# A graph-attention and expert kernel: the adjacency strip in two transfers and two signs instructions instead of four

## The diff under test

Each half of a strip is loaded by one transfer of 2 MB, whose rows are 16 KB long, and turned into signs by one instruction over 4096 columns. In the first stage the two signs stand at tiles 2 and 6 of a group, where four stood at tiles 0, 2, 4 and 6. In the rounds one half is done ahead of the softmax's exp and the other half after it, where it was one quarter ahead and three after. The buffers keep their size; the semaphores count halves.

```diff
-        raw = [raw_all[:, q * C:(q + 1) * C] for q in range(Q)]
+        raw = [raw_all[:, h * 2 * C:(h + 1) * 2 * C] for h in range(2)]
...
             def load_strip(t):
-                for q in range(Q):
-
-                    sp.wait_ge(a_sg, t * Q + q + 1)
+                for h in range(2):
+
+                    sp.wait_ge(a_sg, t * 2 + h + 1)
                     sp.nop(nofuse=True)
-                    sp.dma_start(raw[q], adj[bass.ds(t * P, P), q * C:(q + 1) * C]).then_inc(raw_in[q], 16)
+                    sp.dma_start(raw[h], adj[bass.ds(t * P, P), h * 2 * C:(h + 1) * 2 * C]).then_inc(raw_in[h], 16)
...
-            def signs(t, par, q):
-
-                act.wait_ge(raw_in[q], t * 16 + 16)
-                act.wait_ge(pe_fold, t * 2 + q // 2 + 1)
+            def signs(t, par, h):
+
+                act.wait_ge(raw_in[h], t * 16 + 16)
+                act.wait_ge(pe_fold, t * 2 + h + 1)
                 act.nop(nofuse=True)
-                act.activation(sg[par][:, q, :], raw[q], ACT.Sign, bias=minus_half[:, 0:1],
-                               saturate=False).then_inc(a_sg, 1)
+                act.activation(sg[par][:, 2 * h:2 * h + 2, :].rearrange("p q c -> p (q c)"), raw[h], ACT.Sign,
+                               bias=minus_half[:, 0:1], saturate=False).then_inc(a_sg, 1)
 
             def group(g, par, i, behind, ahead):
                 for r in range(GROUP):
                     transposes(g * GROUP + r, r)
-                    if r % 2 == 0:
-                        signs(g, par, r // 2)
+                    if r % 4 == 2:
+                        signs(g, par, r // 4)
...
                 if do.ahead:
                     signs(u + LAG + 1, 1 - par, 1)
-                    signs(u + LAG + 1, 1 - par, 2)
-                    signs(u + LAG + 1, 1 - par, 3)
...
             def fold(t, par, h):
 
-                pe.wait_ge(a_sg, t * Q + 2 * h + 2 + Q)
+                pe.wait_ge(a_sg, t * 2 + h + 1 + 2)
```

More of the change, by code:

```diff
@@ L244, in gat_moe @@
         mean_out = sem("mean_out")
-        raw_in = [sem(f"raw_in{q}") for q in range(Q)]
+        raw_in = [sem(f"raw_in{h}") for h in range(2)]
         a_sg = sem("a_sg")
@@ L667, in _ @@
             act.sem_inc(a_xT, 4)
-            act.sem_inc(a_sg, Q)
+            act.sem_inc(a_sg, 2)
             act.sem_inc(a_h, 2)
@@ L730, in _ @@
                 count_tail(u, u)
-            for q in range(Q):
-                signs(LAG, 0, q)
+            for h in range(2):
+                signs(LAG, 0, h)
             def step(u, par, do):
```

## The program it belongs to

```python
h = layernorm(x)
Wh = h @ W
e = leaky_relu((Wh @ a1)[:, None] + (Wh @ a2)[None, :], 0.2)
e = where(adj > 0, e, MASK_VAL)
x = x + elu(softmax(e, axis=1) @ Wh)
h = layernorm(x)
expert = argmax(h @ router_w.T + router_b)     # one of 32 per token
x = x + relu(relu(h @ W1[expert] + b1[expert]) @ W2[expert] + b2[expert])
```

## Baseline

| | before |
|---|---|
| median of 3 runs | 1319.04 us (1318.51 to 1322.69) |
| profiled execution, time | 1321.83 us |
| profiled execution, span in the trace | 1320.2 us |
| TensorE busy, share of the span | 68% |
| VectorE busy | 67% |
| ScalarE busy | 55% |
| GpSimd busy | 47% |
| signs, 128x2048 | 256 instructions, 499.1 us, 1991 ns each |
| adjacency transfers | 256 of 1024 KB |
| mean granted TensorE clock | 0.822 |

### Its profile

The page is one execution under the profiler, slowest core; times in us unless marked ns, Lnnn a source line. Parts: engine busy times, 40 slices in busy tenths (PEclk is TensorE's granted clock), DMA queues, the critical chain, the costliest instruction groups (busy, mean ns, idle before and its releaser), DMA issues.

```text
span 1320.2 us, 24956 instructions
## 1 busy us (share of the span) xinstructions
PE 903.8 (68%) x3974; PEld 578.7 (44%) x4012; DVE 886.1 (67%) x4331; ACT 730.7 (55%) x1275; POOL 626.6 (47%) x637
## 2 busy tenths in 40 slices
PE   3878837677677776677666777766777565377884
PEld 2545524444344444444443444444444454265553
DVE  6767637777777767777677777777776656444442
ACT  2757747665666665666656666556664111045553
POOL 4111144555455554555545555545555565145553
PEclk9999968778877778778788777778878666589998
DMA  6999979999988999889898888998885555043442
GB/s 236 338 340 348 358 271 371 348 327 340 336 326 326 329 331 334 336 321 336 328 347 335 314 337 325 328 331 337 323 332 161 140 140 143 13 128 118 145 131 75
DMA packets 112557, 365.74 MB, mean 277 GB/s; under 512 B 29270, under 2 KB 64047, under 8 KB 79745
## 3 DMA queue, kind: packets, MB, share of 16 engines
q1 hardware_dynamic: 84066, 305.18, 64.1%
q0 software_dynamic: 27712, 60.06, 13.7%
q10 hardware_dynamic: 736, 0.05, 0.0%
HBM read 352.06 MB, written 32.05 MB: 291 GB/s over the span
## 4 chain that ended last, share of the span: by engine, by line
PE 27%; issue 22%; DVE 19%; DMA 13%; POOL 7%; another core or an unknown queue 4%; ACT 3%; DVEq 2%; SPq 1%; ACTq 0%; POOLq 0%
DMA G_all<-wh_table,idx 9%; PE psF L1463 8%; POOL G_all L581 6%; PE psO L1525 5%; PE psO L1639 3%; PE psW L1452 2%; ACT sg L687 2%; ACT xT L679 2%; PE psW L1495 1%; DMA regions<-x,posu 1%; DVE xn L1121 1%; DVE top_word L855 1%; PE psW L1511 1%; DVE lidx L1136 1%
## 5 line engine op out<-in xcount | busy, mean ns | idle before, releaser
L687 ACT ACTIVATE sg<-raw_all,minus_half 128x2048 fp8e4<-128x2048 int32 x256 | 499.1, 1991 | 0.0
L581 POOL DMA_INDIRECT G_all<-wh_table,idx x384 | 408.5, 1064 | 137.9 <-issue 128.3
L1463 PE MATMUL psF<-sg,fold_w 128*128 128x512 fp8e4 x1024 | 330.5, 481 | 0.0
L603 POOL DMA_INDIRECT regions<-x,posu x64 | 67.4, 1054 | 310.5 <-DVE idx L1012 168.3
L701 ACT ACTIVATE hh<-psO,rden 128x256 f32<-128x256 f32 x64 | 30.4, 474 | 311.1 <-DVE xn L1121 310.9
L1525 PE MATMUL psO<-G_all,diag 128*128 128x256 f32 x640 | 183.8, 442 | 4.8 <-DVE diag L1077 3.6
L1463 PEld LDWEIGHTS psF<-sg,fold_w 128*128 128x128 fp8e4 x1024 | 113.6, 119 | 144.6 <-issue 89.0
L1525 PEld LDWEIGHTS psO<-G_all,diag 128*128 128x128 f32 x640 | 138.9, 227 | 25.5 <-issue 5.4
L1511 PE MATMUL psW<-slot_s,to_row 128*128 128x11 f32 x128 | 34.1, 342 | 131.6 <-DVE slot_s L1048 89.7
L642 POOL DMA_INDIRECT out_x<-yb,tok x81 | 79.1, 977 | 86.7 <-DVE yb L1400 53.1
L855 DVE MAX8 top_word<-psF 128x8 f32<-128x256 f32 x256 | 102.6, 424 | 11.0 <-PE psF L1465 3.7
(11 more groups left out here) (214 smaller groups left out, 1814.0 us busy)
## 6 DMA issues: line engine op xcount, KB each, us to landing
raw_all<-in_adj SPq DMA_DIRECT2D x256, 1024.0 KB
xb<-regions SPq DMA_DIRECT2D x84, 130.0 KB
wh_table<-G_all POOLq DMA_DIRECT2D x8, 1040.0 KB, 10.3
w_sb<-in_x SPq DMA_DIRECT2D x8, 1024.0 KB, 8.6
xr<-in_x SPq DMA_DIRECT2D x64, 128.0 KB
G_all<-wh_table,idx POOLq DMA_INDIRECT x384
regions<-pad_row SPq DMA_DIRECT2D x32, 130.0 KB
w_sb<-in_L_ffn_W SPq DMA_DIRECT2D x8, 256.0 KB
```

Of the source, the lines that this page charges most:

```text
L581: pool.indirect_dma_start(out=G[par][:, k, :], out_offset=None, in_=table[:, :], in_offset=bass.IndirectOffsetOnAxis(ap=idx[par][:, k:k + ...
L603: pool.indirect_dma_start(out=region[:, :], out_offset=bass.IndirectOffsetOnAxis(ap=posu[par][:, 0:1], axis=0), in_=x1[par][:, :], in_offs ...
L687: act.activation(sg[par][:, q, :], raw[q], ACT.Sign, bias=minus_half[:, 0:1], saturate=False).then_inc(a_sg, 1)
L1463: pe.matmul(words, fold_w[:, j, :], sg[par][:, 2 * h:2 * h + 2, j * WORDS:(j + 1) * WORDS], start=(j == 0), stop=False)
```

## Timing with the edit

Slower: a run takes 3.0% more time than it did.

The changed kernel took 1361.15 us (median of 10 runs, 1360.22 to 1373.13) against 1322.73 us of the kernel before in the same 10 rounds: a ratio of 1.030, 95% interval 1.028 to 1.033. The profiled execution took 1359.63 us, with a span of 1358.0 us.

What follows compares the result with a forecast made beforehand. It took the first stage to be held by ScalarE's copies and signs and TensorE's fold, with sign-free copies at VectorE's pace. 1319 us plus 6 us there plus 1 us in the rounds gave 1326 us, range 1312 to 1350 us.

Steps and rivals of the forecast that it cites:

- That the loss would come in the first stage, and that the place of the signs costs there: First stage: a 3.8 us sign replaces a 1.9 us one ahead of the last copy; 0.7 us lost per group, 6 us in all.
- 1.3 us per tile: First stage: estimated pace of copies with no sign between them, set by VectorE, busy 147.24 of 220 us.
- the adjacency bytes stay and that the signs show no wait for them: Adjacency loads: bytes unchanged and no sign waiting for them; no time was added for them.
- That the rounds would hide the later exp: Rounds: exp moves 0.7 us later behind the first sign, nearly all hidden before VectorE's reciprocal; 1 us over the rounds.
- The case that was to make it much slower, gathers that queue behind longer rows: Rounds: gathers queue behind rows twice as long, half a microsecond in each of 55 rounds, giving 1350 us; slower overall 0.5.
- The case that was to make it faster, a first stage paced by ScalarE alone: First stage: copies and signs overlap the fold better, by 0.8 us in eight groups, giving 1312 us; chance of faster 0.2.

## Looking back

### Why the prediction was wrong

It said 1326 us, 1312 to 1350 us; the kernel took 1361.15 us. The main cause is that the signs and releases of a strip became two lumps in the first stage. That has two costs: the load of the next group's x stands behind 2 MB that are released only by the second double sign, and two signs of 3.7 us interrupt the copies of the transposed tiles. Each of the two costs some 22 to 25 us where it stands alone (1346.01 us with two transfers, four single signs and x behind the transfers, against 1320.74 us with x between them; 1345.44 us with two double signs and x between the transfers, against the same 1320.74 us with single signs). The end of the first stage, the last copy of a transposed tile, says the same without what varies behind it: it comes at 163.9 us with neither cost, at 185.5 us with the lumps but not the wait for x, at 189.3 us with the wait but not the lumps, and at 202.1 us with both. Together they cost 38 us, less than their sum, so they partly overlap. The lump is the cause and the long rows are not: with the double signs and the old four transfers the kernel took 1362.98 us, and with two long transfers, four signs and x moved between them 1320.74 us, as before.

**That the loss would come in the first stage, and that the place of the signs costs there,** was right, but the term was mis-sized: it was put at 0.7 us per group and 6 us in all. With x out of the way a group takes about 20.4 us (19.6 to 20.9) in place of some 17.2 us: 3.2 us per group, and 22 to 25 us in all. The estimate let tiles without a sign between them run at VectorE's busy time, 1.3 us per tile; the window that it cites, 147.24 us busy in 220 us, gives 1.5 us over a period of 17.57 us and eight tiles. The trace shows a chain through three engines in its place. In the group of that kernel (double signs, x between the halves) from 108.76 to 128.35 us, the copy of tile 3 comes right behind the first lump, TensorE does the table rows of tile 3 in 1.11 us, and only then come the transposes of tile 5: the copies of tiles 5 and 6 start at 9.1 and 11.0 us into the group, against 8.3 and 9.7 us in most groups of the kernel before. The second lump then puts the copy of tile 7 4.1 us behind that of tile 6, 3.1 us before. Four signs spread over the tiles fill ScalarE's waits for the other engines; two lumps leave these waits empty and then hold the others up.

TensorE's clock adds to this. The group shown is the only one of this kernel after the first whose granted clock (third number from the end) stayed at 1.00, and the shortest. The group ahead of it and this group (length, busy us of TensorE, its weight loads, VectorE, ScalarE and GpSimd, granted clock, DMA share, GB/s), and then TensorE's table rows of tile 3 in the group ahead:

```profile
87.82:108.76 20.94, 15.52 (x65) 10.02 (x66) 13.61 (x54) 11.99 (x34) 2.58 (x2) 0.92 0.87 308
108.76:128.35 19.59, 13.93 (x65) 8.99 (x66) 12.93 (x54) 11.89 (x35) 2.58 (x2) 1.00 0.88 317
```

```profile
95.64 2.06 PE L1456 MATMUL psW<-w_aug,xT 128*128 128x258 f32 x4 [2.45 <-ACT xT L685]
```

They take 2.06 us in place of 1.11 us, and the copies of tiles 5 and 6 start at 10.4 to 10.5 and 12.0 to 12.2 us in the groups with a clock of 0.92, which take 20.2 to 20.9 us against 19.6 us. With each double sign done by two instructions in a row, three groups after the first stayed at 1.00 and took 19.65 to 20.35 us, and three did not and took 20.84 to 21.37 us. So of the 3.2 us about 1 us comes with the lower clock after the wait in the lump (an estimate from these periods), and the rest from the order of the work.

**The wait for x was not in the prediction at all.** It said that the adjacency bytes stay and that the signs show no wait for them. Both nearly hold after as well (8.6 us of waiting in 128 signs), but the step from there to "the loads cost nothing" failed: a transfer that nobody waits for still stands in the queue ahead of one that somebody does. SyncE issues x behind the strip, so x inherits the release of the last part and its length. Its landing went from 8.6 to 13.8 us, and the chain of the first stage became a loop: double sign, load of the half, load of x, statistics, normalising, transposes, copies, double sign. While the loop waits for its end the DMA runs dry. The DMA line of after from 100 to 118 us, in 40 slices (busy tenths):

```profile
DMA  9999999795996999591000000000000960897989
```

Some 5 us of this period move nothing. With the load of x put between the halves it lands after 6.2 us and 15.7 us come back. The order shown here fits the Trainium skill, "DMA: Bandwidth & Descriptors", section "Queues, rings and completion order": SyncE's transfers share one row of rings, and each DMA engine takes the descriptors of a ring in their order. The trace agrees: behind a half that is issued at 113.1 us, no packet of x moves before 119 us.

**That the rounds would hide the later exp** was right. The exp now stands behind a double sign and starts 3.6 us after the start of that sign, against 3.0 us after the start of the single sign before, but VectorE's reciprocal that needs it starts 4.2 us after the sign's start in both. From the end of the first stage the kernels take 1156.1 us before and 1155.9 us after. One round of after, in the timeline of ScalarE and VectorE:

```profile
614.67 3.70 ACT L687 ACTIVATE sg<-raw_all,minus_half 128x4096 fp8e4<-128x4096 int32 x1
618.28 0.29 ACT L717 ACTIVATE pr<-ee,nmx 128x16 f32<-128x16 f32 x1
...
618.84 0.16 DVE L1071 RECIPROCAL rden<-den 128x1 f32<-128x1 f32 x1
```

**The case that was to make it much slower, gathers that queue behind longer rows,** is not what happened, though its first half shows. (Its price does not come out as written either: half a microsecond in each of 55 rounds is 27.5 us, which gives 1353.5 us on top of 1326 us and 1346.5 us on top of 1319 us, not 1350 us.) From 300 to 950 us VectorE waits for gathers 25.9 us after and 2.5 us before. The lines of after and then of before (engine, line, what it waited for; us, times, longest):

```profile
DVE slot_s L1046 <- DMA G_all<-wh_table,idx: 25.9, 23, 3.3
```

```profile
DVE slot_s L1048 <- DMA G_all<-wh_table,idx: 2.5, 4, 1.5
```

In the other kernels with 2 MB transfers this wait is 20.1 to 31.4 us, but for one with 4.8 us; in those with 1 MB transfers it is 3.0 us or none. The rounds are no longer for it. Another wait of VectorE, in front of the copy of the tail row, falls from 96.5 us to 71.9 us, which would pay for it; but that wait falls as well, to 61.0 us, in the kernel whose gathers cost 4.8 us, so that the one pays for the other is not shown.

**The case that was to make it faster, a first stage paced by ScalarE alone,** did not come either: from 75 to 165 us ScalarE is busy for 45.58 us of 90 after, against 60.93 us before.

### What to carry to other kernels

When a transfer is made larger or is released later, look at what is issued behind it on the same queue: the small load that the next stage needs may be the one that pays, and moving it ahead by one line is cheap to try. Long instructions on an engine that also serves a short loop between other engines belong where that engine waits anyway, as four single signs did here (double signs at other tiles were not tried); merging two of them saves little (3.70 against 3.84 us) and costs the place in between. That an engine's total work stays the same says little on a loop through three engines.

### What the runs showed of the hardware that was not expected

The SyncE queue moved the same 305 MB in 59.6% of a span of 1358.0 us, against 64.1% of 1320.2 us: about 809 us of the 16 engines in place of 846 us. In the rounds the DMA share is 0.86 in place of 0.90 at the same 331 GB/s. The longer rows alone do not explain it: with the double signs and four transfers of the old 8 KB rows, released in pairs, it was 60.3% of 1362.8 us, some 822 us, and 0.88 in the rounds. How much of the rest is the rows' is not shown. No time changed with it: behind the first stage the two kernels are equally long.

The waits also cost TensorE its clock. Windows of after:

```profile
97.50:101.10 3.60, 1.90 (x10) 1.14 (x9) 1.97 (x8) 3.60 (x4) 0.00 (x0) 1.00 0.99 354
101.10:106.60 5.50, 2.96 (x8) 2.01 (x9) 2.07 (x8) 1.18 (x10) 0.00 (x0) 0.52 1.09 414
106.60:109.20 2.60, 2.60 (x9) 1.98 (x8) 1.76 (x7) 1.08 (x8) 0.00 (x0) 0.50 0.52 221
```

TensorE had waited 2.46 us for a copy behind the lump, and its granted clock (third number from the end) went from 1.00 to 0.50, which is 1.2 in place of 2.4 GHz; a wait of 1.79 us for VectorE, which had waited for x, followed at the low clock. The four matmuls of a tile's table rows took 1.93 to 2.06 us in place of 1.04 to 1.11 us. From 75 to 165 us the clock is 0.98 before and 0.83 after; it is 0.93 with double signs and the load of x between the halves, 0.90 with two transfers, single signs and x behind them, and 1.00 with two transfers, single signs and x between them. The Trainium skill, "TensorE: Matmul & The Clock Gate", Part 1, describes the throttled state as the default that activity releases; the trace agrees, in that the clock falls after TensorE's waits and is at 1.00 again from 113.3 to 118.0 us. How much of the whole loss is the clock's share was not measured apart.
